# Attention on one core: phases of two key tiles over all 1024 queries in place of steps of two key tiles over 512

**Profile.** How to read it: one execution, slowest core, us unless ns; L and a number is a source line. 1 busy time by engine, 2 the same in 40 slices (tenths; PEclk the granted TensorE clock), 3 DMA queues, 4 the chain that set the end, 5 groups by cost and what they waited for, 6 DMA issues and landing times.

```text
span 2898.2 us, 47726 instructions
## 1 busy us (share of the span) xinstructions
PE 2807.7 (97%) x11136; PEld 1339.2 (46%) x11136; DVE 2411.4 (83%) x4162; ACT 1712.4 (59%) x3012; POOL 1920.4 (66%) x920
## 2 busy tenths in 40 slices
PE   7999999899999999999999999999999999999995
PEld 5888887644333333333333333333333333333331
DVE  6555555588999999999999999999999999999997
ACT  4333333266666666666666666666666666666664
POOL 1000000068888888888888888888888888888884
PEclk9999999999999999999999999999999999999997
DMA  7666667333443343333433433333433333333342
GB/s 256 227 227 217 221 226 243 113 86 101 103 105 103 103 103 103 103 103 103 103 103 103 103 103 103 103 103 103 103 103 103 103 103 103 103 103 103 103 104 80
DMA packets 203159, 360.99 MB, mean 125 GB/s; under 512 B 70960, under 2 KB 123312, under 8 KB 203120
## 3 DMA queue, kind: packets, MB, share of 16 engines
q1 hardware_dynamic: 203120, 360.52, 43.8%
HBM read 190.26 MB, written 101.97 MB: 101 GB/s over the span
## 4 chain that ended last, share of the span: by engine, by line
PE 63%; DVE 7%; issue 5%; ACT 5%; DMA 0%; DVEq 0%; ACTq 0%; SPq 0%
PE pv L866 29%; PE qk_max L138 18%; PE score L850 14%; DVE negmax L154 4%; DVE x_sb L1048 2%; ACT L930 1%; ACT probs L930 1%; ACT L961 1%; DVE probs L1004 1%; PE qk_max L880 1%; PE pv L145 1%; ACT std L961 1%; DVEq L150 0%; DMA recip<-recip_rows 0%; DMA v_sb_<-v_rows 0%
## 5 line engine op out<-in xcount | busy, mean ns | idle before, releaser
L930 ACT ACTIVATE probs<-score 128x512 f32<-128x512 f32 x2048 | 1108.1, 595 | 781.5 <-PE score L850 777.4
L154 DVE TENSOR_REDUCE negmax<-qk_max 128x1 f32<-128x512 f32 x2048 | 1362.8, 681 | 188.1 <-PE qk_max L138 185.0
L866 PE MATMUL pv<-probs,vv_sb 128*64 128x512 f32 x4096 | 1105.5, 618 | 0.0
L1117 POOL TENSOR_TENSOR probs<-probs 128x1024 f32<-128x1024 f32 x252 | 608.0, 2413 | 590.1 <-PE pv L866 587.5
L138 PE MATMUL qk_max<-k_sb,q_sb 97*128 97x512 f32 x2048 | 906.7, 449 | 21.3 <-DVE negmax L154 18.4
L138 PEld LDWEIGHTS qk_max<-k_sb,q_sb 97*128 97x128 f32 x2048 | 379.1, 187 | 785.0 <-issue 355.0
L1122 POOL TENSOR_TENSOR added<-probs 128x1024 f32<-128x1024 f32 x252 | 618.5, 2455 | 141.5 <-DVE probs L1004 124.7
L850 PE MATMUL score<-q_sb,k_sb 99*128 99x512 f32 x2048 | 658.5, 400 | 14.1 <-ACT probs L930 7.5
L1004 DVE TENSOR_REDUCE probs<-probs 128x128 f32<-128x384 f32 x1024 | 594.1, 581 | 0.0
L850 PEld LDWEIGHTS score<-q_sb,k_sb 99*128 99x128 f32 x2048 | 388.5, 190 | 87.0 <-ACT probs L930 32.1
L866 PEld LDWEIGHTS pv<-probs,vv_sb 128*64 128x64 f32 x4096 | 202.6, 134 | 410.2 <-issue 356.1
(11 more groups left out here) (71 smaller groups left out, 1938.6 us busy)
## 6 DMA issues: line engine op xcount, KB each, us to landing
q_sb<-q_hi SPq DMA_DIRECT2D x256, 128.0 KB
k_sb<-k_hi SPq DMA_DIRECT2D x256, 128.0 KB
raw<-x SPq DMA_DIRECT2D x32, 512.0 KB, 6.8
raw<-kv SPq DMA_DIRECT2D x32, 512.0 KB, 3.4
q_hi<-out_hi SPq DMA_DIRECT2D x32, 512.0 KB, 2.7
q_lo<-out_lo SPq DMA_DIRECT2D x32, 512.0 KB, 4.0
k_hi<-out_hi SPq DMA_DIRECT2D x32, 512.0 KB, 2.7
k_lo<-out_lo SPq DMA_DIRECT2D x32, 512.0 KB, 3.5
```

The source lines that it names most:

```text
L154: dve.tensor_reduce(self.negmax2[:, j % 2, half, n:n + 1], self.qk_max[:, bank, :], AX_X, ALU.max, negate=True).then_inc(self.max_taken, 1)
L866: mm = pe.matmul(pv[64 * n:64 * n + 64, half, :], vv_sb[:, j, kt, :], probs[:, (2 * j + half) % 4, kt, :], start=(m % 4 == 0), stop=(m % 4 ...
L930: act.activation(probs[:, (2 * j + half) % 4, 2 * (m % 4) + n, :], score[:, bank_of(2 * MACROS * j + 2 * m + n), :], ACT.Exp, scale=SCALE) ...
L1117: pool.tensor_tensor(exps[:, 3:5, :], exps[:, 3:5, :], exps[:, 5:7, :], ALU.add).then_inc(last_added, 1)
```

**Timings so far.**

| What | Busy us in all, or count | Mean ns of one |
|---|---|---|
| PE, all / share of the span | 2807.7 / 97% | |
| DVE, all / share | 2411.4 / 83% | |
| POOL, all / share | 1920.4 / 66% | |
| ACT, all / share | 1712.4 / 59% | |
| PV matmuls L866, x4096 | 1105.5 | 618 |
| Maxima matmuls L138, x2048 | 906.7 | 449 |
| Score matmuls L850, x2048 | 658.5 | 400 |
| Maxima on VectorE L154, x2048 | 1362.8 | 681 |
| Sum of three exponentials L1004, x1024 | 594.1 | 581 |
| Exp L930, x2048 | 1108.1 | 595 |
| PV out of PSUM on ScalarE L940, x256 | 155.7 | 608 |

**Computes.**

```python
# x, kv: 8 x 512 x 1024; 16 heads of 32 channels
q = einsum('oc,bct->bot', Wq, x) + bq      # k, v likewise from kv
attn = softmax(where(kv_mask, (q * scale) @ k, -inf))      # per head, 1024 x 1024
mean = attn @ v
std  = sqrt(relu(attn @ (v * v) - mean * mean))
out  = (masked_instance_norm(x) * std + mean) * mask
```

**Modification.** A head is walked in 4 phases of two key tiles, each for all 1024 queries. In a phase TensorE does maximum (two matmuls, both key halves), score (two query halves), maximum, score, and then the PV products of the phase before, four matmuls; columns 0 to 63 of PV now hold the first 512 queries and 64 to 127 the last 512, in one bank, so that nothing is folded. One VectorE instruction takes a maximum over 1024 keys from a pair of banks; there are two pairs, and the second also takes the transpose and the sums. ScalarE, no longer VectorE, copies the sums out. The sums of exponentials go over 1024 queries at a time.

```diff
-    def max_tile(self, pe, g, j, n, half):
...
+    def max_job(self, pe, g, j, n):
+        s, head = j % self.GH, 4 * g + j
+        if n == 0:
             pe.wait_ge(self.qk_in[s], 7 * 16 * (g + j // self.GH + 1))
+        wait(pe, self.max_taken, self.JOBS * head + n - 1)
+        for half in range(2):
+            cols = slice(half * self.QH, (half + 1) * self.QH)
+            mm = pe.matmul(self.qk_max[:, n % 2, half, :], self.q_sb[0:self.MAX_ROW, s, n * P:(n + 1) * P],
+                           self.k_sb[0:self.MAX_ROW, s, cols], start=True, stop=True)
+        mm.then_inc(self.max_ready, 1)
...
+        dve.tensor_reduce(self.negmax[:, j % 2, n:n + 1], self.qk_max[:, n % 2, :, :], AX_XY, ALU.max,
+                          negate=True).then_inc(self.max_taken, 1)
...
+                for kt in range(PER * p, PER * (p + 1)):
+                    for half, cols in enumerate(halves()):
+                        mm = pe.matmul(pv[64 * half:64 * half + 64, :], vv_sb[:, j, kt, :],
+                                       probs[:, j % 2, kt, cols], start=(kt == 0), stop=(kt == KT - 1))
                 mm.then_inc(pv_done, 1)
...
             def body(g):                                   # TensorE
                 for j in range(GH):
...
+                    head = 4 * g + j
+                    for p in range(PHASES):
+                        if p == 1 and has_head(g, j + 1):
+                            mx.turn(pe, g, j + 1, JOBS * (head + 2) + 2 if has_head(g, j + 2) else JOBS * HEADS)
+                        for kt in range(PER * p, PER * (p + 1)):
+                            if has_head(g, j + 2):
+                                if kt == 1 and j == 1 and exists(g - 1):
+                                    pe.wait_ge(sums_taken, 2 * g)
+                                if kt == 3:
+                                    pe.wait_ge(mx.rows_done, head + 2)
+                                mx.max_job(pe, g, j + 2, kt)
+                            scores(g, j, kt)
+                        if p:
+                            products(g, j, p - 1)
...
+                        if j == 0 and p == PHASES - 1 and exists(g - 1):
+                            sums(g - 1, JOBS * (head + 3))
...
+            def take_sums(f):                              # ScalarE
+                wait(act, sums_stored, 16 * f)
+                for half, cols in enumerate(halves()):
+                    act.wait_ge(sums_ready, 2 * f + half + 1)
+                    act.activation(sum_sb[:, cols], qk_max[:, mx.SCRATCH_PAIR, half, :], ACT.Copy
+                                   ).then_inc(sums_taken, 1)
...
+                    for p in range(PHASES):                # ScalarE
+                        for kt in range(PER * p, PER * (p + 1)):
+                            exp(g, j, kt)
+                        if p == 0 and j:
+                            take_pv(g, j - 1)
...
+                        if p == 2 and has_head(g, j + 1):
                             square_v(g, j + 1)
...
+                        if j == 0 and p == 0 and exists(g - 2):
+                            mean_squared(g - 2)
+                        if j == 0 and p == 1 and exists(g - 2):
+                            normalise(g - 2)
+                        if j == 0 and p == 2 and exists(g - 2):
+                            relu(g - 2)
+                        if j == 0 and p == 3 and exists(g - 1):
+                            take_sums(g - 1)
+                        if j == 0 and p == 3 and exists(g - 2):
                             root(g - 2)
...
+                    for p in range(PHASES):                # VectorE
+                        if p == 1 and has_head(g, j + 1):
+                            mx.take_rows(dve, g, j + 1)
+                        if has_head(g, j + 2):
+                            for n in range(PER * p, PER * (p + 1)):
+                                mx.take_max(dve, g, j + 2, n)
+                        if p >= 2:
+                            add_first(g, j, p - 2)
...
-            def fold(f):
```

More of the change, by code:

```diff
@@ L141, in turn @@
[L141 to L147, removed]
-        head = 4 * g + j
[L150 to L154, removed]
@@ new lines, in take_max, with take_rows @@
+    def take_max(self, dve, g, j, n):
+        head = 4 * g + j
+        dve.wait_ge(self.max_ready, self.JOBS * head + n + 1)
+        if n == 0:
+            wait(dve, self.turned, head - 1)
+        dve.tensor_reduce(self.negmax[:, j % 2, n:n + 1], self.qk_max[:, n % 2, :, :], AX_XY, ALU.max,
+                          negate=True).then_inc(self.max_taken, 1)
+    def take_rows(self, dve, g, j):
+        head = 4 * g + j
+        turned = self.qk_max[0:self.KT, self.SCRATCH_PAIR, 0, 0:P]
+        dve.wait_ge(self.turned, head + 1)
+        if j:
+            dve.wait_ge(self.maxrow_in[j - 1], 32 * (g + 1))
+        dve.tensor_copy(self.negmax_rows[:, 0, :], turned).then_inc(self.rows_hi, 1)
+        dve.wait_ge(self.rows_hi, head + 1)
+        dve.tensor_tensor(self.negmax_rows[:, 1, :], turned, self.negmax_rows[:, 0, :].bitcast(F32),
+                          ALU.subtract).then_inc(self.rows_done, 1)
@@ L537, in first_heads @@
                 if MAX0 <= t < MAX0 + mx.KT:
[L538 to L541, removed]
+                    mx.take_max(dve, 0, 0, t - MAX0)
                 if t == ROWS0:
-                    for part in range(2):
-                        mx.take_rows(dve, 0, 0, part)
+                    mx.take_rows(dve, 0, 0)
                 if MAX1 <= t < MAX1 + mx.KT:
-                    for half in range(2):
-                        mx.take_max(dve, 0, 1, t - MAX1, half)
+                    mx.take_max(dve, 0, 1, t - MAX1)
             dve.wait_ge(mx.ones_done, 1)
@@ L733, in attend @@
         LAST = NG - 1
-        SUMS_AT = MACROS - 2
-        SUM_TILE = [2 * KT * 2 + 2 * m for m in (SUMS_AT, SUMS_AT + 1)]
-        SUM_BANK = [bank_of(i) for i in SUM_TILE]
         LATE = 2
+        HEADS = GH * NG
         def over_groups(eng, body):
@@ L759, in has_head, with halves @@
             return not (is_last(g) and j >= GH)
+        def halves():
+            return [slice(h * QH, (h + 1) * QH) for h in range(2)]
         @block.sync
@@ L768, in load_v, with regroup @@
                              ).then_inc(v_in[s], 16)
[L770 to L778, removed]
+            def regroup(f):
+                wait(sp, scaled, 2 * f)
+                for j in range(GH):
+                    settled_wait(sp, pv_taken, 4 * f + j + 1)
+                    for n, cols in enumerate(halves()):
+                        for dst, at in ((mean_raw, 2 * n), (sq_raw, 2 * n + 1)):
+                            sp.dma_start(dst[j * HD:(j + 1) * HD, cols], pv_sb[at * HD:(at + 1) * HD, j, :]
+                                         ).then_inc(regrouped[j], 16)
             def sums_to_queries(f):
@@ L842, in _, with scores @@
         def _(pe):
-            def scores(g, j, m):
-                if m == 0:
+            def scores(g, j, kt):
+                if kt == 0:
                     pe.wait_ge(maxrow_in[j], 32 * (g + 1))
-                for n in range(2):
-                    i = 2 * MACROS * j + 2 * m + n
+                for half, cols in enumerate(halves()):
+                    i = 2 * KT * j + 2 * kt + half
                     wait(pe, probs_ready, TILES_PER_GROUP * g + before_in_bank(i) + 1)
-                    kt = 2 * (m % 4) + n
@@ L850, in scores @@
                     pe.matmul(score[:, bank_of(i), :], k_sb[0:ROWS, j, kt * P:(kt + 1) * P],
[L851 to L858, removed]
-                    pe.wait_ge(vsq_ready, 2 * (head + 1))
[L860 to L867, removed]
-                mm.then_inc(pv_done, 1)
@@ L870, in sums @@
[L870 to L882, removed]
+                              q_sb[0:ROWS, j, cols], start=True, stop=True).then_inc(score_ready, 1)
@@ new lines, in sums @@
+            def sums(f, jobs):
+                late = (GH - LATE) if is_last(f) else 0
+                pe.wait_ge(totalled, 4 * f + 4 - late)
+                wait(pe, late_total, late)
+                pe.wait_ge(max_taken, jobs)
+                for half, cols in enumerate(halves()):
+                    for h in range(GH):
+                        mm = pe.matmul(qk_max[h * HD:(h + 1) * HD, mx.SCRATCH_PAIR, half, :], ones[:, :],
+                                       added[:, h, cols], start=True, stop=True)
+                    mm.then_inc(sums_ready, 1)
@@ L884, in body @@
             def body(g):
                 for j in range(GH):
-                    for m in range(MACROS):
-                        scores(g, j, m)
-                        with_sums = j == 0 and m >= SUMS_AT and exists(g - 1)
-                        if with_sums:
-                            sums(g - 1, m - SUMS_AT, TILES_PER_GROUP * g + before_in_bank(SUM_TILE[m - SUMS_AT]) + 1)
-                        elif has_head(g, j + 2):
-                            mx.max_tile(pe, g, j + 2, m, 0)
```

(155 more changed lines are left out.)

161 lines of the change are left out of this document (41 added, 120 removed).

**Estimate beforehand.** TensorE was taken as the bound. About 0.2 us a group over some 30 groups (6 us), less 7 for two first groups, plus 2 for the end and 6 for unseen waits, gave 2906 us, range 2850 to 2945.

**Outcome.** Slower: a run takes 2.8% more time than it did.

The changed kernel takes 2980.4 us (2976.8 to 2985.9) where the kernel before takes 2899.1 us: 1.0281 times as long, 95% interval 1.0267 to 1.0296. The range of the prediction ended at 2945 us.

A forecast was written before the change was run, and what follows sets the result against it.

The forecast's parts named there:

- The gain of the phases: TensorE's phases: half the passages into PV, 4.07 us where two old steps took 4.30; 0.23 us in each of 16, 3.7 a group.
- The strongest way to the faster side: PV over four tiles also loses 0.15 us of start and drain inside a phase: 2.4 us more a group, about 2835 us.
- ScalarE's wait: End of a group's first head: sums, copies, then root delay the next Exp; TensorE stalls about 3.2 us, before about 0.4.
- What follows that wait: TensorE behind the ScalarE stall: no cost counted beyond the stall's about 3.2 us a group; no lowered clock forecast.
- The rows that VectorE takes late: TensorE waiting for rows from VectorE: with the square behind the first phase's PV copy, some 0.9 us a group.
- the square on ScalarE: The square behind the copy of PV in the first phase: with the late rows, some 0.9 us a group.
- The group before: Length of a group of the old kernel: 1700 / 24 = 70.8 us.
- 3.7 us of gain against 3.9 of loss: The balance per group: minus 3.7 plus 3.9, about 0.2 us slower, 6 us over some 30 groups.

**Why the prediction was wrong.**

The main cause of the measured outcome (2980.4 us, where 2906 was forecast): apart from waits, the phases of two key tiles made a group of four heads 6.8 us shorter, but two waits stop TensorE in each group. It waits 3.16 us for ScalarE, which copies the sums and then does the root, and runs at half clock behind that in every group; and it waits 2.48 us for VectorE, with the half clock behind it in 6 of 23 groups. Together they cost 9.1 us a group (6.0 and 3.1), with 1.1 us in smaller waits. With the copies of the sums put back to VectorE, and nothing else undone, the first wait went, the second shrank to about 0.25 us in all but two groups, and the kernel took 2779.7 us instead of 2980.4, 4% less than the kernel before; so it is not the phases that are slow.

- **The gain of the phases: right in kind, put too small.** It was put at 0.23 us a phase (4.07 us for two old steps of 2.15), 3.7 us a group. A phase takes 3.96 us, so the gain is 0.34, 5.4 us a group. The maxima and scores take 2.09 us, where 2.10 was forecast; PV over two tiles takes 1.87 us from start to start, where 1.97 was estimated and two old ones took 2 x 1.01. The strongest way to the faster side that the forecast named, a PV that loses 0.15 us more in each phase, thus came for two thirds, and the waits took what it gave. What the fewer passages into PV give was read from the traces, not tried by itself.
- **ScalarE's wait: right.** Behind the sums ScalarE copies them and does the root before the next Exp. 3.2 us of waiting were worked out from the copies (2 x 0.6), the table loads (2 x 1.28) and the root (1.06), against three score banks; 3.16 us were measured. With the root put ahead of the copies the wait was 0.79 us.
- **What follows that wait: the step that failed.** The forecast counted a wait as its own length. Behind it TensorE's granted clock is 0.50 for 6.6 us, PV takes 3.68 us instead of 1.94, and that costs 2.6 us a group more, which the forecast put at nothing. That the idle time does it was shown by adding work: with 12 more matmuls a group issued into the wait the phase of the wait and the next took 11.3 us together instead of 13.9. With the wait at VectorE moved as well, the same 12 matmuls a group took the kernel from 2948.9 to 2883.8 us at a full clock. The Trainium skill, in TensorE: Matmul & The Clock Gate, "What's actually happening", says that the throttled clock is the default state and that activity releases it. The trace agrees, with 0.50 right behind the idle stretch and 1.00 again some 6.6 us later.
- **The rows that VectorE takes late: mis-sized.** These are the turned maxima of a head, which VectorE must take out of a pair of banks before TensorE may use it again. They were put, with the square on ScalarE, at 0.9 us a group. The waits on ScalarE's extra work came to 1.1 us, and the rows alone to 3.1: one phase takes 7.07 us instead of 3.96. With VectorE's additions of the mean moved out from ahead of the rows, that phase took 3.95 us. In the old kernel such an addition took 1.27 us in the mean. Here the one ahead of the rows takes 2.84 us: it starts 0.07 us after a GpSimd addition of 2.36 us and ends 0.55 us after that one, while the group's other addition takes 0.67 us with GpSimd idle. In the run with the sums on VectorE the two started within 0.01 us of each other, and it took 0.69 us while GpSimd's took 2.93. The Trainium skill, in SBUF — State Buffer, "Who interferes with whom", says that a VectorE instruction with two SBUF inputs contends with a GpSimd instruction that reads SBUF, and that the order of issue decides which of them blocks. The trace agrees that one of the two is held to the other's end, either way round; which was issued first can't be read where they start within 0.01 us.
- **The group before: a little too short.** 70.8 us came from counting 24 table loads in a stretch of 1700 us; the sums of neighbouring groups start 72.0 us apart. The forecast's sum does not use the 70.8, but the difference hid a loss: beside its 32 steps of 2.15 us and some 1.75 us of sums the old group took about 1.5 us in and around its waits, where 0.4 was put.

In the sum, 3.7 us of gain against 3.9 of loss became 6.8 against 10.2. Without the half clock, some 2.6 us behind ScalarE's wait and 0.4 behind the rows in the mean, the changed group would take an estimated 72.4 us, 0.4 more than the old one, about what was forecast. That is luck, though: a gain that was put too small and waits that were put too short nearly cancel.

What stayed open: the additions of the mean were moved one phase later to free the rows, and the kernel took 2948.9 us; 2.2 of the 3.1 us a group were lost again in two later phases, where the second addition took 2.69 us beside GpSimd's. With the sums on VectorE too it took 2812.0 us, 32 us more than without that move. An order in which VectorE's two-input additions never meet GpSimd's was not tried. Why the wait of 2.48 us lowered the clock in some groups and not in others is not shown.

**What to carry to other kernels.**

When work moves to an engine that the critical one waits on, lay out that engine's queue in time at the place where it arrives: a cheap copy ahead of a long chain (here 1.2 us ahead of 3.6 us with table loads) delays the whole chain by the time at which its input comes. Count a wait of TensorE like those here (2.48 and 3.16 us) with the slow matmuls behind it, not by its length alone; filling it with matmuls that nobody needs tells the two apart. Take the time of a two-input VectorE addition from a row with the same neighbour on GpSimd: its mean in the changed kernel hides 0.67 and 2.84 us, and no row of the old kernel (1.1 and 1.44 us) showed the longer one.

**What the runs showed of the hardware.**

- A wait of 3.16 us lowered the granted clock to 0.50 behind it in every group of the changed kernel between 1000 and 2750 us. A wait of 2.48 us did so in 6 of 23 groups there, in all groups when the root had been moved ahead of the copies of the sums, and in 18 of 24 when the wait of 3.16 us had been filled with matmuls. Waits of 0.79 us (with the root ahead) and of 0.73 to 1.05 us (with VectorE's additions of the mean a phase later) did not: PV was at full speed behind all of them. So removing one wait's low clock can bring it to another wait.
- VectorE's reduction over 1536 elements from SBUF took 1.92 us, and its maximum over 1024 from PSUM 1.215 us. The maximum took the same beside GpSimd's additions as without them (1.214 and 1.216 us), unlike the additions with two inputs in SBUF; the reduction stood beside them in every row, at 1.89 to 1.93 us.
